# First layer of a four-layer cross-attention stack: both batches of a pair of heads taken together on TensorE

### Which function is being tuned?

```python
h = einsum('od,bdl->bol', Wq[i], z1ss[:, :, s:e]) + einsum('od,bdl->bol', Wi[i], u1ss[:, :, s:e])  # i = 0, 1
q, k, v = split(concatenate(chunks, axis=2), 3, axis=1)      # 16 heads of 64
score = einsum('bndi,bndj->bnij', q + r_w_bias, k) * SCALE
prob = softmax(score, axis=-1)
attn_vec = einsum('bnij,bndj->bndi', prob, v)
x = einsum('od,bdl->bol', Wo, attn_vec) + bo + z1ss
return (x - mean(x)) * rsqrt(var(x) + LN_EPS)                 # over the 128 features
# then layers 1, 2 and 3 (16, 16 and 32 heads over 256 features)
```

### What does the change do?

The last four units are no longer ordered by entry. In the loop a turn is a pair of heads: TensorE makes both scores, both values, q, k, one transpose, both v, the other transpose. The turned probabilities get a second buffer, v0 a third, and the two values of a pair go to different halves of `ps_t`. VectorE, ScalarE and GpSimd are reordered to match. In later layers calls are only split by halves, in the same order.

```diff
-UNITS0 = [(m, b) for m in range(PAIRS - 2) for b in range(B)] + [(m, b) for b in range(B) for m in (PAIRS - 2, PAIRS - 1)]
+UNITS0 = [(m, b) for m in range(PAIRS) for b in range(B)]
+V_SLOTS = 3
-        v0 = sb("v0", [P, 2, B, CH * P])
+        v0 = sb("v0", [P, V_SLOTS, B, CH * P])
-        pt = sb("pt", [P, 2, 512])
+        pt = sb("pt", [P, 2, 2, 512])
...
 # TensorE: turn0
-                    pe.wait_ge(o_copied, n)
+                    pe.wait_ge(o_copied, n - n % 2)
 # TensorE: values0
-                    pe.wait_ge(pt_copied[jt], n + 1)
+                    pe.wait_ge(pt_copied[jt], n // 2 * 2 + 2)
-                        mm = pe.matmul(ps_t[HALF[h], 0, 0:LEN], v0[:, m % 2, b, ...],
-                                       pt[:, jt, h * LEN:(h + 1) * LEN], ...)
+                        mm = pe.matmul(ps_t[HALF[h], n % 2, 0:LEN], v0[:, m % V_SLOTS, b, ...],
+                                       pt[:, n % 2, jt, h * LEN:(h + 1) * LEN], ...)
...
 # TensorE: order
+            for b in range(B):
+                piece0_v(1, b)
             pe.wait_ge(ident_loaded, 16)
-            for n in range(TAIL):
-                m, b = UNITS0[n]
-                turn0(n)
-                if n == 0:
-                    piece0_v(1, 0)
-                    piece0_v(1, 1)
-                    scores0(n + 2)
-                elif n < TAIL - 1:
-                    scores0(n + 2)
-                piece0("qk"[b], m + 2)
-                values0(n)
-                piece0_v(m + 2, b)
-            scores0(TAIL + 1)
+            turn0(0)
+            scores0(2)
+            piece0("q", 2)
+            turn0(1)
+            scores0(3)
+            values0(0)
+            values0(1)
+            piece0("k", 2)
+            turn0(2)
+            for b in range(B):
+                piece0_v(2, b)
+            turn0(3)
+            for m in range(1, PAIRS - 2):
+                scores0(2 * m + 2)
+                scores0(2 * m + 3)
+                values0(2 * m)
+                values0(2 * m + 1)
+                piece0("q", m + 2)
+                piece0("k", m + 2)
+                turn0(2 * m + 2)
+                for b in range(B):
+                    piece0_v(m + 2, b)
+                turn0(2 * m + 3)
+            scores0(TAIL + 2)
+            scores0(TAIL + 3)
+            values0(TAIL)
+            values0(TAIL + 1)
...
-            turn0(TAIL)
-            scores0(TAIL + 2)
             start_sum(0)
-            values0(TAIL)
-            out0(0, 4, 0)
-            turn0(TAIL + 1)
-            scores0(TAIL + 3)
-            out0(4, PAIRS - 2, 0)
-            values0(TAIL + 1)
             start_sum(1)
-            out0(PAIRS - 2, PAIRS, 0)
+            out0(0, PAIRS - 1, 0)
+            turn0(TAIL + 2)
+            out0(0, 2, 1)
+            turn0(TAIL + 3)
+            values0(TAIL + 2)
...
-            turn0(TAIL + 2)
-            out0(0, 3, 1)
-            values0(TAIL + 2)
+            values0(TAIL + 3)
+            out0(2, 3, 1)
+            out0(PAIRS - 1, PAIRS, 0)
+            out0(3, PAIRS, 1)
             k1(0)
             q1(0)
-            turn0(TAIL + 3)
-            out0(3, PAIRS - 1, 1)
             scores(1, 0, 0)
             v1(0)
-            values0(TAIL + 3)
             scores(1, 0, 1)
...
 # VectorE: loop
+            for m in range(1, PAIRS - 2):
+                row_max0(2 * m + 2)
+                row_max0(2 * m + 3)
+                recip(2 * m + 2, 4)
+                copy_q0(m + 2)
+                copy_k0(m + 2)
+                copy_pt(2 * m + 2)
+                copy_v0(m + 2, 0)
+                recip(2 * m + 3, 4)
+                copy_v0(m + 2, 1)
+                copy_pt(2 * m + 3)
...
 # ScalarE: loop
+            for m in range(1, PAIRS - 2):
+                if m + 3 < PAIRS:
+                    round_w(m + 3)
+                exps0(2 * m + 2)
+                copy_o0(2 * m)
+                copy_o0(2 * m + 1)
+                copy_q0(m + 2)
+                exps0(2 * m + 3, (0, 1))
+                copy_k0(m + 2)
+                copy_pt(2 * m + 2)
+                exps0(2 * m + 3, (2, 3))
+                copy_pt(2 * m + 3)
...
 # GpSimd: loop
+            for m in range(1, PAIRS - 2):
+                split_w(m + 2)
+                normalize(2 * m + 2)
+                normalize(2 * m + 3)
```

More of the change, by code:

```diff
@@ L88 @@
     [("q0_0", 0), ("k0_0", 1), ("v0_0_0", 0), ("v0_0_1", 1), ("q0_1", 0), ("k0_1", 1), ("v0_1_0", 0), ("v0_1_1", 1)]
-    + [(use, bank) for m in range(2, PAIRS) for use, bank in ((f"q0_{m}", 0), (f"v0_{m}_0", 1), (f"k0_{m}", 0), (f"v0_{m}_1", 1))]
+    + [(use, bank) for m in range(2, PAIRS) for use, bank in ((f"q0_{m}", 0), (f"k0_{m}", 1), (f"v0_{m}_0", 0), (f"v0_{m}_1", 1))]
     + [("acc_0", 1), ("acc_1", 0),
@@ L474, in values0 @@
                 for jt in range(CH):
-                    pe.wait_ge(pt_copied[jt], n + 1)
+                    pe.wait_ge(pt_copied[jt], n // 2 * 2 + 2)
                     for h in range(2):
-                        mm = pe.matmul(ps_t[HALF[h], 0, 0:LEN], v0[:, m % 2, b, jt * P + h * 64:jt * P + (h + 1) * 64],
-                                       pt[:, jt, h * LEN:(h + 1) * LEN], start=jt == 0, stop=jt == CH - 1,
+                        mm = pe.matmul(ps_t[HALF[h], n % 2, 0:LEN], v0[:, m % V_SLOTS, b, jt * P + h * 64:jt * P + (h + 1) * 64],
+                                       pt[:, n % 2, jt, h * LEN:(h + 1) * LEN], start=jt == 0, stop=jt == CH - 1,
                                        skip_group_check=True)
@@ L617, in values1 @@
                         for p in range(2):
-                            turned = pt[:, jt, (p * 2 + e) * P:(p * 2 + e + 1) * P]
+                            turned = pt[:, n % 2, jt, (p * 2 + e) * P:(p * 2 + e + 1) * P]
                             row_o, row_sum = (part * 2 + p) * 32, ((1 - part) * 2 + p) * 32
@@ L711, in values2 @@
                         for pl in range(4):
-                            turned = pt[:, pl // 2, (pl % 2 * 2 + e) * P:(pl % 2 * 2 + e + 1) * P]
+                            turned = pt[:, n % 2, pl // 2, (pl % 2 * 2 + e) * P:(pl % 2 * 2 + e + 1) * P]
                             w = ones_2[:, (1 - e) * DH:(3 - e) * DH] if sums else vpad2[:, b, t * 4 + pl, e * 32:(e + 1) * 32]
@@ L748, in values3 @@
                     for half in range(2):
-                        turned = pt[:, half, p * P:(p + 1) * P]
+                        turned = pt[:, n % 2, half, p * P:(p + 1) * P]
                         row_o, row_sum = (g % 2) * 64 + half * 32, (1 - g % 2) * 64 + half * 32
@@ L775, in _ @@
             pe.wait_ge(exp_done, N0)
-            turn0(TAIL + 2)
-            out0(0, 3, 1)
-            values0(TAIL + 2)
+            values0(TAIL + 3)
+            out0(2, 3, 1)
+            out0(PAIRS - 1, PAIRS, 0)
+            out0(3, PAIRS, 1)
             k1(0)
             q1(0)
-            turn0(TAIL + 3)
-            out0(3, PAIRS - 1, 1)
             scores(1, 0, 0)
             v1(0)
-            values0(TAIL + 3)
             scores(1, 0, 1)
-            turn(1, 0, 0)
-            out0(PAIRS - 1, PAIRS, 1)
+            turn(1, 0, 0, (0,))
+            turn(1, 0, 0, (1,))
             scores(1, 0, 2)
             values(1, 0, 0)
-            turn(1, 0, 1)
+            turn(1, 0, 1, (0,))
+            turn(1, 0, 1, (1,))
             q1(1)
@@ L799, in _ @@
             scores(1, 0, 3)
-            turn(1, 0, 2)
+            turn(1, 0, 2, (0,))
+            turn(1, 0, 2, (1,))
             scores(1, 1, 0)
             values(1, 0, 2)
-            turn(1, 0, 3)
+            turn(1, 0, 3, (0,))
+            turn(1, 0, 3, (1,))
             v1(1)
@@ L809, in _ @@
             scores(1, 1, 2, (0,))
-            turn(1, 1, 0)
+            turn(1, 1, 0, (0,))
+            turn(1, 1, 0, (1,))
             out_product(1, 0)
@@ L814, in _ @@
             scores(1, 1, 2, (1,))
-            turn(1, 1, 1)
+            turn(1, 1, 1, (0,))
+            turn(1, 1, 1, (1,))
             scores(1, 1, 3)
@@ L825, in _ @@
             values(1, 1, 2)
-            turn(1, 1, 3)
+            turn(1, 1, 3, (0,))
+            turn(1, 1, 3, (1,))
             inner(1, 0, 1)
@@ L843, in _ @@
             scores(2, 0, 1)
-            turn(2, 0, 0)
+            turn(2, 0, 0, (0,))
+            turn(2, 0, 0, (1,))
             values_in3()
@@ L847, in _ @@
             l2in(1)
-            turn(2, 0, 1)
+            turn(2, 0, 1, (0,))
+            turn(2, 0, 1, (1,))
             q2(1)
@@ L854, in _ @@
             scores(2, 1, 1)
-            turn(2, 1, 0)
+            turn(2, 1, 0, (0,))
+            turn(2, 1, 0, (1,))
             turn_norm(2, 0)
@@ L859, in _ @@
             inner(2, 0, 0)
-            turn(2, 1, 1)
+            turn(2, 1, 1, (0,))
+            turn(2, 1, 1, (1,))
             inner(2, 0, 1)
@@ L876, in _ @@
             scores(3, 0, 1, (1,))
-            turn(3, 0, 0)
+            turn(3, 0, 0, (0,))
+            turn(3, 0, 0, (1,))
             l3in(1)
@@ L882, in _ @@
```

(207 more changed lines are left out.)

### What did one profiled run look like?

The page is one execution under the profiler, slowest core; times in us unless marked ns, Lnnn a source line. Parts: engine busy times, 40 slices in busy tenths (PEclk is TensorE's granted clock), DMA queues, the critical chain, the costliest instruction groups (busy, mean ns, idle before and its releaser), DMA issues.

```text
span 254.9 us, 5358 instructions; the slowest of 8 cores (252.5 to 254.9 us)
## 1 busy us (share of the span) xinstructions
PE 232.1 (91%) x2122; PEld 188.8 (74%) x2122; DVE 160.2 (63%) x308; ACT 148.4 (58%) x412; POOL 84.2 (33%) x76
## 2 busy tenths in 40 slices
PE   7599999999999999899999999999989999787661
PEld 2498888878888788797878788787749788655550
DVE  2238566455666453357998961837793449999943
ACT  3248476576766645326755686036659159989910
POOL 6044274744637414420300228676020301000101
PEclk9679999999999999999999999999999999999995
DMA  5999519406200000000993000000000000000000
GB/s 129 286 360 324 156 17 254 129 16 171 90 0 3 0 4 0 3 0 0 269 278 118 1 3 3 0 0 3 0 1 3 0 3 0 4 0 3 0 23 21
DMA packets 4696, 17.02 MB, mean 67 GB/s; under 512 B 704, under 2 KB 2496, under 8 KB 4032
## 3 DMA queue, kind: packets, MB, share of 16 engines
q1 hardware_dynamic: 4672, 16.68, 22.0%
HBM read 16.42 MB, written 0.26 MB: 65 GB/s over the span
## 4 chain that ended last, share of the span: by engine, by line
PE 75%; DVE 15%; ACT 4%; DMA 3%; issue 2%; SPq 0%; POOLq 0%; ACTq 0%; POOL 0%; DVEq 0%
PE ps_w L416 11%; PE ps_t L477 6%; PE ps_w L428 6%; PE ps_s L607 6%; PE ps_s L445 6%; PE ps_t L467 6%; PE ps_t L568 4%; DVE probs L1083 4%; PE ps_w L660 4%; DVE negmax L1091 3%; PE ps_w L669 3%; PE ps_s L622 3%; PE ps_s L669 3%; DMA z_raw<-ctx_dram 3%; PE ps_w L499 3%; DVE sums_inv L1098 2%
## 5 line engine op out<-in xcount | busy, mean ns | idle before, releaser
L1535 ACT ACTIVATE probs<-probs,negmax 128x128 f32<-128x128 f32 (+1 forms) x128 | 44.0, 418 | 15.4 <-DVE negmax L1091 15.1
L1702 POOL TENSOR_TENSOR probs<-probs,rsum 128x1024 f32<-128x1024 f32 (+1 forms) x16 | 29.4, 1840 | 40.2 <-DVE rsum L954 39.5
L1484 ACT ACTIVATE probs<-ps_s,negmax 128x256 f32<-128x256 f32 x64 | 29.6, 480 | 2.1 <-DVE negmax L959 1.8
L1542 ACT COPY pt<-ps_t 128x512 f32<-128x512 f32 x40 | 21.6, 582 | 13.9 <-PE ps_t L568 13.6
L1098 DVE RECIPROCAL sums_inv<-ps_s 64x128 f32<-64x128 f32 (+1 forms) x20 | 19.1, 956 | 15.3 <-PE ps_s L624 7.5
L1091 DVE TENSOR_REDUCE negmax<-probs 128x4 f32<-128x512 f32 (+1 forms) x40 | 26.6, 673 | 0.6
L416 PE MATMUL ps_w<-z_hi,w_hi 128*128 128x256 f32 x64 | 20.6, 322 | 3.4 <-DVE z_lo L980 3.0
L568 PE MATMUL ps_t<-ident,probs 128*128 128x128 f32 x160 | 21.9, 277 | 0.6 <-ACT probs L1535 0.6
L568 PEld LDWEIGHTS ps_t<-ident,probs 128*128 128x128 f32 x160 | 17.9, 141 | 4.8 <-issue 2.4
L1083 DVE SCALAR_TENSOR_TENSOR probs<-ps_s,mask_t 128x512 f32<-128x512 f32 x24 | 16.4, 683 | 6.6 <-PE ps_s L700 3.8
L1692 POOL TENSOR_TENSOR w_lo<-w_raw,w_hi 128x1024 fp32r<-128x1024 f32 x7 | 16.6, 2371 | 11.5 <-ACT w_hi L1463 11.5
(11 more groups left out here) (165 smaller groups left out, 531.6 us busy)
## 6 DMA issues: line engine op xcount, KB each, us to landing
w_raw<-w_dram SPq DMA_DIRECT2D x7, 768.0 KB, 6.6
m_w<-wm_dram SPq DMA_DIRECT2D x2, 2048.0 KB, 13.6
a_w<-wa_dram SPq DMA_DIRECT2D x2, 1024.0 KB, 10.6
row<-rows_dram SPq DMA_DIRECT2D x1, 1376.0 KB, 12.6
w_raw<-w_dram SPq DMA_DIRECT2D x3, 256.0 KB, 7.7
a_w<-wa_dram SPq DMA_DIRECT2D x1, 704.0 KB, 8.5
wo<-wo_t_dram SPq DMA_DIRECT2D x1, 512.0 KB, 13.0
z_raw<-x_dram SPq DMA_DIRECT2D x1, 256.0 KB, 2.8
```

The costliest lines, as they stand in the source:

```text
L1484: ins = nc.scalar.activation(probs[:, slot, j * LEN:(j + 1) * LEN], ps_s[:, n % 2, h, it * LEN:(it + 1) * LEN], ACT.Exp, bias=negmax[:, sl ...
L1535: ins = nc.scalar.activation(part, part, ACT.Exp, bias=negmax[:, n % 4, j:j + 1], scale=1.0)
L1702: nc.gpsimd.tensor_tensor(pv, pv, rsum[:, n % 4, first:4].unsqueeze(2).broadcast_to(list(pv.shape)), ALU.mult).then_inc(probs_ready, 1)
```

### How fast was the old version?

| | |
|---|---|
| Time, median of 3 runs (lowest to highest) | 255.65 us (255.53 to 256.04) |
| Profiled execution: its own time, its span (slowest core) | 256.72 us, 254.9 us |
| Spans of the 8 cores | 252.5 to 254.9 us |
| Busy: TensorE, VectorE, ScalarE, GpSimd | 232.1 us (91%), 160.2 (63%), 148.4 (58%), 84.2 (33%) |
| Chain that ended last, by engine | PE 75%, DVE 15%, ACT 4%, DMA 3%, issue 2% |
| ScalarE exponentials of the first layer (L1484) | 64, 480 ns each |
| Longest waits from 20 to 100 us | GpSimd 39.5 us for VectorE's reciprocals; ScalarE 12.0 us for q |
| Last scores of the first layer start, first scores of the second layer start | 97.78 us, 112.34 us |

### What happened to the run time?

Run time went up by 7.3%.

| | before | changed |
|---|---|---|
| Time, median of 4 runs (lowest to highest) | 255.85 us (255.53 to 256.67) | 275.5 us (273.82 to 295.83) |
| Ratio to the kernel before, 95% interval | | 1.0728 [1.0644, 1.0813] |
| Profiled execution: its own time, its span | 256.72, 254.9 us | 273.82, 272.0 us |
| Spans of the 8 cores | 252.5 to 254.9 us | 264.7 to 272.0 us |
| Mean granted clock of the 8 cores | 0.972 to 0.989 | 0.949 to 0.986 |

A forecast was written before the change was run, and what follows sets the result against it. TensorE was taken to bound the first layer's loop but to run idle after the change; +7 us over five pairs, about 2 at its start and a longer layer end gave 255.65 + 10, less about 1: 264.5 us, range 258.5 to 269.5.

The forecast's parts named there:

- Switches of tile shape: First layer's steady loop: each shape change costs TensorE about 0.2 us; five fewer per pair take 1.0 us off.
- One softmax chain does not fit into the pair: Loop: second transposes wait for GpSimd's normalization; 12.4 us a pair against 11.02, TensorE idle 2.3, +7 over five pairs.
- The start of the loop: Ahead of the first layer's loop: about 2 us of the same softmax wait, paid once.
- the end of the layer: First layer's end: second layer's first scores 21.7 us after last pair's first scores, moving from 112.3 to about 124 us.
- 1.6 us of TensorE's later work: By the second layer's first scores, 1.6 us of TensorE's later work was to be already done.
- about 1 us more comes back as slack: Behind the first layer: later stages keep their lengths, and about 1 us comes off the sum for slack.
- The sum, at full clock: Whole kernel: 255.65 + 10, less about 1 for slack, gives 264.5 us.
- The way to the other side: Loop: normalizations early enough, five pairs 1.0 us less each, longer tail eating a part, about 252 us; faster 0.12.

### Why was the prediction right on the loop and wrong on the size?

The changed kernel takes 18.6 us more, where 264.5 us, +9, was forecast with an upper bound of 269.5 us. The direction was right, the time outside the range. Two things were wrong in the sum: it left out the slower clock behind the gaps (7.4 us), and it was about 2.5 us short at full clock, because time that was to come back behind the layer never came.

**The main cause of the outcome** is that TensorE runs dry once in every pair of heads. The second unit's transposes wait 1.83 us for GpSimd's normalization, which is late because ScalarE makes half of that unit's exponentials only after the q copy, the k copy and a probability copy, and VectorE the reciprocal only after its copies. This costs twice: the wait itself, and on seven of the eight cores a stretch of 3.4 us at a granted clock of 0.50 behind some or all of the gaps. With the exponentials and the reciprocal moved ahead, and everything else kept, the ratio to the kernel before fell from 1.0728 to 1.0132: that ordering accounts for 15 of the 18.6 us.

Point by point:

- *Switches of tile shape are worth 0.2 us each, 1.0 us a pair.* Nearly right. With the loop fed (exponentials and reciprocal moved ahead, most of the odd units' normalization left out) a pair took 10.15 us against 11.02: 0.87 for five, where 1.0 was forecast.
- *One softmax chain does not fit into the pair; it takes 12.4 us with TensorE idle for 2.3.* Right in mechanism and nearly in size: 12.2 and 1.83 at full clock, 6.3 us over five pairs where 7 was forecast.
- *The start of the loop costs about 2 us, the end of the layer moves the second layer's first scores 21.7 us behind the last pair's.* Measured on the one core that kept its clock in the loop: 1.6 us, and 22.1. The second layer's first scores moved by 10.6 us (111.65 to 122.28); the forecast had them move by nearly 12.
- *1.6 us of TensorE's later work is already done by then, and about 1 us more comes back as slack.* This step failed too, by a smaller amount: on that core the end moved by 11.4 us, 0.8 more than the second layer's start, while the forecast had the end move by some 9, which is less than the start of the second layer. The cost of the layer's end was read from traces and by subtraction (3.5 us); no run undid it alone.
- *The sum, at full clock.* This step failed, and it is the one that took the time out of the range. The prediction foresaw TensorE idle for some 2 us of each pair and went on to price every matmul after the gap at full speed. The time is that of the slowest of eight cores, and on the one that was slowest in the profile four pairs out of five took 13.68 us instead of 12.2. With seven matmuls of no use put into each gap, the wait unchanged, the clock stayed at 1.00 on all cores and the time was 267.44 us. The difference, 1.0728 - 1.0438 of 255.85, is 7.4 us: the missing term. Without it the time would have been inside the range, though still 2.9 us above the forecast. That the core with a full clock had a span of 264.7 us, close to the 264.5 forecast, is a coincidence and no hit: a span is about 1.8 us shorter than the time (272.0 against 273.82), and the kernel before had 253.3 us on this core, so the shift was 11.4 us where 9 was forecast.
- *The way to the other side: TensorE stays fed, about 252 us.* It does not hold even when the feeding is granted: fed all through the loop, with most of the odd units' normalization left out, the kernel took 256.22 us, ratio 0.998 [0.9946, 1.0014]. The start and the end of the layer cost some 4 us there, as much as the loop gains.

The Trainium skill, page "TensorE: Matmul & The Clock Gate", section "Part 1: The HAM clock gate", says that the engine's clock is passed at half or at full rate according to how busy it has just been, and that the hardware's watching runs freely and does not start with the kernel, so that the moment of a change varies. This case's traces agree: behind a gap on the slowest core the granted clock went from 1.00 to 0.50 and back to 1.00, and gaps of the same length slowed that core's pairs four times and those of another core never.

### What carries over to other kernels?

When two units of work are merged, lay the whole dependent chain (here scores, maximum, exponentials, reciprocal, normalization, transposes) out in the new program order of every engine, and check that its last link still ends before the busiest engine runs out of other work. If a gap appears on TensorE, price it twice: the idle time, and matmuls behind it at half clock on an unknown number of cores, when the metric is the slowest core. Cores whose spans differ by their clock, more than in the kernel before (7.3 us here against 2.4), are the sign, and cheap filler matmuls in the gap are the test.

### What did the runs show of the hardware that was not expected?

- Idle gaps of only 1.83 us, one in every 12.2 us, are enough: in the changed kernel the granted clock was 0.50 for 3.4 us behind a gap (52.9 to 56.3 us on core 5, for instance), 1.5 us lost each time. In the profiled execution this happened 30 times on seven cores, and each time the clock fell 1.0 to 1.6 us after TensorE had resumed, not during the gap. It does not follow every gap: one core had no slowed pair, the others one to five of five, and once a core had one, every later pair of its loop was slowed too.
- With filler matmuls in the gap, so that 0.27 us of it was left, this never happened (eight cores, 28 to 124 us, clock 1.00). A single gap of 1.34 us near 30 us, which every core has in the changed kernel and in its three variants, was not followed by a lower clock either; a single one of 1.8 us, ahead of the loop in the kernel with the exponentials and the reciprocal moved ahead, was, on two of eight cores.
